# Convolution edges: ScalarE adds both quads of a pair into the node sums before it runs silu and square

## The diff under test

ScalarE's loop over pairs gets another order. Before, a pair's calls were copies(2p-4), square(2p+4), silu(2p), copies(2p-3), square(2p+5), silu(2p+1). Now both copies come first, and each silu comes ahead of the square that it used to follow. The calls themselves, their number, the buffers and all other engines' loops stay as they are.

```diff
                 copies(g, starts)
+                copies(g + 1, starts)
+                silu(2 * p)
                 square(2 * p + 4)
-                silu(2 * p)
-                copies(g + 1, starts)
+                silu(2 * p + 1)
                 square(2 * p + 5)
-                silu(2 * p + 1)
```

## The program it belongs to

```python
def mesh_conv(x, src, dst, ea, w1, b1, g, bt, w2, b2):
    m = jnp.concatenate([x[dst], x[src], ea], axis=-1) @ w1 + b1
    m = jax.nn.silu(group_norm(m, g, bt))          # 8 groups of 16 features
    m = m @ w2 + b2
    n = x.shape[0]
    out = jax.ops.segment_sum(m, dst, num_segments=n)
    cnt = jax.ops.segment_sum(jnp.ones((dst.shape[0],), m.dtype), dst, num_segments=n)
    return out / jnp.clip(cnt, 1.0)[:, None]
```

## Where the time went without the edit

| What | Value |
|---|---|
| Time, median of 3 runs (lowest to highest) | 9674.87 us (9669.61 to 9690.84) |
| Profiled execution: time, span | 9681.64 us, 9679.1 us |
| PE (TensorE matmul) busy | 7193.1 us, 74% |
| DVE (VectorE) busy | 6850.3 us, 71% |
| POOL (GpSimd) busy | 6549.7 us, 68% |
| ACT (ScalarE) busy | 4147.7 us, 43% |
| Conv gathers, L537 POOL, x3232 | 3078.0 us busy, 1311.2 us idle before |
| Conv square, L593 ACT, x808 | 488.3 us busy, 1838.1 us idle before |

### One profiled run, no edit

How to read it: one execution, slowest core, us unless ns; L and a number is a source line. 1 busy time by engine, 2 the same in 40 slices (tenths; PEclk the granted TensorE clock), 3 DMA queues, 4 the chain that set the end, 5 groups by cost and what they waited for, 6 DMA issues and landing times. The chain is left out here.

```text
span 9679.1 us, 181133 instructions
## 1 busy us (share of the span) xinstructions
PE 7193.1 (74%) x44314; PEld 5757.5 (59%) x44314; DVE 6850.3 (71%) x16152; ACT 4147.7 (43%) x19386; POOL 6549.7 (68%) x6618
## 2 busy tenths in 40 slices
PE   3777777776677777777577777777648999999994
PEld 2555555555455555555466666666537988888883
DVE  5888888888788888888766666666675555555556
ACT  0455555554354455555233333333314555555552
POOL 5777777773577777776177777777506777777771
PEclk7999999998899999999688988888858999999996
DMA  5444444442444444444366666666435656565653
GB/s 139 130 133 129 133 128 130 127 130 66 124 131 131 128 130 128 132 125 121 99 182 182 181 181 183 180 181 182 133 84 137 139 133 137 134 137 134 135 134 91
DMA packets 1667962, 1323.23 MB, mean 137 GB/s; under 512 B 578730, under 2 KB 1444339, under 8 KB 1666782
## 3 DMA queue, kind: packets, MB, share of 16 engines
q1 hardware_dynamic: 1427212, 770.46, 29.2%
q0 software_dynamic: 237088, 539.87, 21.4%
q10 hardware_dynamic: 2610, 1.32, 0.1%
HBM read 1250.67 MB, written 60.09 MB: 135 GB/s over the span
## 5 line engine op out<-in xcount | busy, mean ns | idle before, releaser
L537 POOL DMA_INDIRECT conv_gath<-b,plan x3232 | 3078.0, 952 | 1311.2 <-issue 911.8
L884 POOL DMA_INDIRECT gat_gath<-g,idx x1616 | 1687.5, 1044 | 734.7 <-issue 492.6
L884 POOL DMA_INDIRECT attn_gath<-kv,plan x1616 | 1657.4, 1026 | 723.7 <-issue 492.2
L573 PE MATMUL conv_sums<-conv_hot,conv_m 128*128 128x128 f32 x6464 | 991.1, 300 | 1067.4 <-ACT acc L612 1041.3
L573 PEld LDWEIGHTS conv_sums<-conv_hot,conv_m 128*128 128x128 f32 x6464 | 852.8, 206 | 1452.6 <-issue 1452.6
L593 ACT ACTIVATE conv_sq<-conv_z 128x512 f32<-128x512 f32 x808 | 488.3, 604 | 1838.1 <-PE conv_z L563 1837.7
L560 PEld LDWEIGHTS conv_z<-conv_win,conv_hotT 128*128 128x128 f32 x6464 | 890.7, 199 | 426.9 <-issue 426.9
L1001 ACT COPY small<-attn_smalls 40x127 f32 x1616 | 419.3, 259 | 1410.2 <-PE attn_smalls L950 1401.9
L610 ACT ACTIVATE acc<-conv_sums,acc 128x1 f32 x3232 | 849.8, 263 | 358.1 <-issue 41.5
L556 PE MATMUL conv_z<-conv_wblock,conv_ea 128*128 128x512 f32 x1616 | 892.8, 636 | 31.9 <-DVE conv_hotT L647 31.9
L656 DVE TENSOR_REDUCE conv_var<-conv_sq 128x32 f32<-128x512 f32 x808 | 550.3, 681 | 508.1 <-ACT conv_sq L593 508.1
(11 more groups left out here) (361 smaller groups left out, 15558.6 us busy)
## 6 DMA issues: line engine op xcount, KB each, us to landing
conv_win<-a SPq DMA_DIRECT2D x3232, 64.0 KB
conv_places<-places SPq DMA_DIRECT2D x202, 512.0 KB
attn_win<-q SPq DMA_DIRECT2D x1616, 64.0 KB
plan<-in_xeT SPq DMA_DIRECT2D x404, 256.0 KB
conv_gath<-b,plan POOLq DMA_INDIRECT x3232
attn_places<-places SPq DMA_DIRECT2D x101, 512.0 KB
plan<-places SPq DMA_DIRECT2D x404, 128.0 KB
attn_gath<-kv,plan POOLq DMA_INDIRECT x1616
```

The lines of the kernel that those rows point to most:

```text
L537: pool.indirect_dma_start(gath[:, b.c * BQ + k, t, :], None, b_table, bass.IndirectOffsetOnAxis(ap=C["src"][:, b.quad(k) * QT + t:b.quad(k ...
L573: mm = nc.tensor.matmul(sums[g % SQ][:, t * P:(t + 1) * P], m[:, g % BQ, t * P:(t + 1) * P], hot[:, g % BQ, t, :], start=True, stop=True)
L884: pool.indirect_dma_start(gath[:, b.c * BQ + k, t, :], None, table, bass.IndirectOffsetOnAxis(ap=rows, axis=0))\
```

## A guess before measuring

The prediction took GpSimd's gathers to bind after the change: 10.56 - 9.98 = 0.58 us a pair, times 404 pairs 234 us, cut to 215 us off 9675 us. It forecast 9460 us, 8 times in 10 between 9425 and 9560.

## On the chip

The edit saved 2.3% of the run time.

The changed kernel takes 9455.49 us (median of 8 runs, 9447.0 to 9475.11) against 9675.09 us (median of 8, 9664.15 to 9690.84): ratio 0.9773, 95% interval 0.9763 to 0.9784, 220 us less. The profiled execution took 9474.66 us, its span is 9473.0 us. The predicted time was 9460 us.

What follows compares the result with a forecast made beforehand.

Steps and rivals of the forecast that it cites:

- a loop of ScalarE and TensorE: From odd square to the pair's last sum: sets 10.56 us a pair before, falls to about 9 us after the change.
- 1.5 to 1.87: Two silus and a square between the copies: 1.87 us leave the stretch, rather 1.5 us as instructions overlap.
- the new floor at GpSimd: Gathers in the convolutions bind next: 0.948 + 0.30 us each, 9.98 us for the eight of a pair.
- the 9.35 us that the prediction gave VectorE: VectorE's time for a pair in the convolution without its wait for ScalarE's square: 9.35 us.
- 0.58 us a pair: Gain per convolution pair, 10.56 less the gathers' 9.98 us; times 404 pairs, 234 us.
- 19 us that the prediction took off for the clock and the ends of the stages: Loss in 1.2 GHz stretches and at stage starts and ends, lowering the gain from 234 to 215 us.
- The way to the other side: Odd square behind silu(2p+1) waits for VectorE's last shift: 0.63 us a pair, 255 us more, 9930 us; slower had chance 0.04.
- TensorE's stretches at the 1.2 GHz level: In the convolutions' steady part, granted clock 0.95: in some stretches TensorE itself binds and nothing is gained.

## Looking back

### Why the prediction was right

Here a pair is two groups of 512 edges, the unit of every engine's loop. A convolution has 202 pairs, and there are two convolutions. The mean pair at full clock is the mean over those pairs of which no part lies in a stretch at TensorE's 1.2 GHz level. The trial kernels were not timed together with the change, so each stands beside the kernel before as it was timed with it (9654 or 9666 us, where it took 9675 us beside the change).

**What set the pace before.** The prediction named a loop of ScalarE and TensorE: after an odd square, ScalarE ran silu, copies, square, silu, copies, and only then could TensorE start the pair's last sum and behind it the pre-activation that the next odd square needs. This is the main cause of the outcome, and the runs show it. The change takes two silus and a square out of that stretch: it shrank from 6.17 to 4.92 us in one pair of each timeline (1.25 us, where the prediction said 1.5 to 1.87), and the mean pair at full clock from 10.14 to 9.03 us. The number of instructions taken out tells the same: one (silu ahead of square alone) gave 9.73 us at full clock, two (copies together alone) 9.35 us. The 9.03 us need not be the loop's own length: VectorE alone is busy 9.05 us a pair in the changed kernel (1439.92 us in 159 pairs), so the loop may be shorter still. With a quarter of the gathers left out, the kernel before stayed at 9634 against 9654 us, so GpSimd did not set its pace.

**What binds after.** The prediction put the new floor at GpSimd, 0.948 + 0.30 us a gather and 9.98 us for the eight of a pair. Measured were 1.257 us and 10.05 us, without a stop, and a mean pair of 10.06 us. With a quarter of the gathers left out of the changed kernel it fell to 9159 us beside 9654 us for the kernel before, a pair of 9.26 us, with VectorE busy 97% of the time. That is the 9.35 us that the prediction gave VectorE, within 0.1 us. With a matmul added that raised the granted clock from 0.93 to 0.96, it stayed at 9450 us against 9666 us for the kernel before, a ratio of 0.9778 where the change alone has 0.9773. So the gathers set the pace, not the clock. The Trainium skill, page "Perfetto Trace Analysis", section "What 'DMA-bound' means", counts the sequencer of the engine that issues the DMAs as a bound of its own, whose profiled time is the making of descriptors and not the transfer. The trace agrees in that GpSimd issues without a stop while the 16 DMA engines are busy only 0.48 of the time (400 to 2000 us). No run here tells issue and transfer apart, as leaving out gathers takes away both.

**The sum.** 0.58 us a pair was predicted and 0.50 us came (10.56 less 10.06). Times 404 pairs that is 202 us, against 206 us between the two profiled spans and 220 us between the medians; the prediction took off 215 us. The per-pair gain was sized a little high because the floor was 10.05 and not 9.98 us. Against this stood 19 us that the prediction took off for the clock and the ends of the stages (234 to 215); no such loss shows, as the pairs alone account for 202 of the 206 us. The two errors are small and offset each other: that the result came within 5 us of the forecast is partly luck, the mechanism is not.

**The way to the other side.** The fear was that the odd square, now behind silu, would wait for VectorE's last shift (the last step of the normalization, which silu reads). In the changed kernel's groups ScalarE's silu has an idle time of 0.2 us in 1700 us. It did not happen. Only where VectorE itself bound, with fewer gathers, did silu wait for it, 49.8 us in 1600 us.

**What the prediction said of the clock, and what it did.** It named TensorE's stretches at the 1.2 GHz level as a reason for a little less gain, and took the clock as it was before the change. That the change would move the clock it did not say: the share of these stretches rose from 0.09 to 0.14 of the time. This cost nearly nothing in the changed kernel, whose pairs at full clock (9.03 us) leave a full microsecond below the gathers' pace to catch up. It decided the outcome of a half of the change: silu ahead of square, with the copies apart, left the kernel at 9640 us against 9654, since the share at 1.2 GHz went to 0.15. With one matmul put into TensorE's wait the same order took 9444 us against 9666, the share being 0.02. The kernel before with this matmul was not run, so how much of the 222 us the clock alone would have given is open. Filling a wait of 1.84 us took the granted clock from 0.93 to 0.99. The Trainium skill, page "TensorE: Matmul & The Clock Gate", section "HAM oscillation — how this bites in real kernels", tells of a kernel whose waits for DMA between bursts of matmuls drop the clock to its lower level again and again. These runs agree in kind; the wait that was filled here is one for ScalarE's copies and not for DMA. Why the share rises when the loop gets shorter by 0.4 us, with the same 1.84 us wait left in it, is not settled.

### What to carry to other kernels

Where one engine's program order puts work that nobody waits for between two pieces that another engine waits for, find the loop through both engines and add up what stands in it; moving that work into the idle time after the pieces pays, though neither engine is busy all the time. Its gain ends at the next bound, and that can be read beforehand: the time per issue of a queue that never stops, times the issues in an iteration (here 8 x 1.25 us). Judge an experiment on a loop of TensorE by the pairs at full clock and by the clock share apart, as a shorter loop may be hidden by a lower clock.

### What the runs showed of the hardware that was not expected

- With a shorter loop TensorE's granted clock was lower; why is not settled. With silu ahead of square and the copies apart, the pair at full clock went from 10.14 to 9.73 us, the share of time at 1.2 GHz from 0.09 to 0.15, and the time hardly moved (ratio 0.9988).
- More matmul work made that same kernel faster: a 128x512 fp32 matmul per pair whose result is thrown away, in a wait of 1.84 us, took it from 9640 us (ratio 0.9988) to 9444 us (ratio 0.9768), with the share at 1.2 GHz at 0.02. Each ratio is to the kernel before as timed alongside.
- High TensorE load did not by itself lower the clock. With fewer gathers TensorE was busy 1321 of 1600 us at a granted clock of 0.98; the changed kernel was busy less, 1283 us, at 0.93.
